# A check's product moved from VectorE to GpSimd in an eight-core graph kernel on Trainium2

## The chip, the cores and the metric

The kernel runs on all eight cores of one Trainium2 chip, each core with its own rows of the output. The metric is the time of one execution on the device in microseconds, that of the slowest core. Each core has TensorE (matrix products, PE in the profile), VectorE (DVE), ScalarE (ACT), GpSimd (POOL) and SyncE (SP, which here only issues transfers).

## The reference

Two layers over a graph of 2048 nodes with 512 features. The adjacency matrix is normalised, mostly zeros, symmetric, with a full diagonal.

```python
def _L0_gnn_ref(x, Coefficient2, A):      # A = adj
    adj = adjacent_mat((A + A.T) * 0.5)   # adds eye, scales by degree ** -0.5 on both sides
    y = Coefficient2 @ adj                # Coefficient2 = adj
    return y @ x
def _L1_gnn_ref(x, adj, W_seq, a1, a2, W_out, b_out):
    seq = (x @ W_seq).reshape(N, H, DH)                    # N 2048, H 16, DH 32
    scores = leaky_relu(score1[:, :, None] + score2[:, None, :], 0.2)
    scores = scores + (1.0 - adj)[None, :, :] * -65500.0
    attn = softmax(scores, axis=-1)
    hidden = einsum('hij,jhd->ihd', attn, seq).reshape(N, 512)
    return elu(hidden @ W_out + b_out)
x = layernorm(x + _L0_gnn_ref(x, adj, adj))
x = layernorm(x + _L1_gnn_ref(x, adj, ...))
```

## The kernel before, in words

Each core owns 256 of the 2048 rows, two blocks of 128. The matrix is taken to have a special form: every non-zero element is the product of the roots of two diagonal elements, and it is symmetric. Then 0/1 marks and a vector of roots stand for it, and few neighbours decide each softmax. The kernel computes by this short way, and beside it checks on the full matrix that the form holds. The verdict is the `flag`; where it is set, a general way (the `else` branches, not run here) computes everything again.

The stages are, with times of the profiled execution:
- to about 87 us: all 16 row blocks of `adj` come in once. VectorE makes marks (`mark`, L835, L837), ScalarE sums rows and leads v, GpSimd takes one power per block (L583), TensorE runs `late_unit` (L1323). VectorE's small operations of `diag_faults` (from L1022) stand in this stage.
- about 87 to 209 us: TensorE runs nine `kept_part` (L1337), each over 16 blocks, with parts of `mix` (L1416) between them, and transposes two gathered blocks of 128 rows (`turn_extra`, L1404). For each `kept_part` ScalarE takes the high part out of PSUM (`lead_z`, L665) and VectorE the rest (`rest_z`, L862). VectorE turns the transposed rows into marks (`mark_extra`, tile `e_cols`, L955). Near the end ScalarE and VectorE split `w_raw` (`w_hi` L723, `w_lo` L1086).
- about 209 to 249 us: the first normalisation, then features and scores of the chosen neighbours on TensorE.
- to the end: softmax over few slots, `weighted` (L1217, L1223), the product with W_out (`ht_hi` L744, `ht_lo` L1111), elu (`normed` L748, `res`), the second normalisation, the verdict (`mark_exact`, `choose_way`) and the stores.

The check runs beside all from 99 us on. The upper triangle is cut into 40 chunks of up to 512 columns (28 of 512, four each of 384, 256 and 128). For chunk `c` the rows of `adj` come into `a_part[c % 4]` and the same of `adj_t` into `t_part[c % 3]`. VectorE compares the two and counts differences (L962), then multiplies `a` by the own row's root and by the row of roots, `rs_row` (L966). The result is 0, or 1 where the form holds. ScalarE squares twice (L671, L673): (2t-1) squared, minus 1, squared, which is 0 for both, and sums it.

```python
nc.vector.scalar_tensor_tensor(out=a, in0=a, scalar=rs[:, k:k + 1], in1=rs_row[:, lo:hi],
                               op0=ALU.mult, op1=ALU.mult).then_inc(scaled, 1)       # L966
```

Order by hand: each engine runs its queue in the order in which it is written, and the 40 chunks are put into it in 14 groups, `checks(0)` to `checks(13)`, with 0, 2, 2, 3, 3, 4, 3, 4, 5, 4, 3, 3, 2, 2 chunks. VectorE and ScalarE each have `checks(g)` at fixed places between their other work. On VectorE: chunks 0 to 3 lie before `take_list` (which gives `list_ready`), group 4 (chunks 7 to 9) before the first three `mark_extra`, group 5 (chunks 10 to 13) before `rest_z(LATE + 3)` and the next three, group 10 (chunks 30 to 32) before `w_lo` and the last `rest_z(LATE + 8)`, groups 11 and 12 around `weighted`, group 13 after `ht_lo`. On ScalarE: group 5 before `lead_z(LATE + 3)`, group 10 before `lead_z(LATE + 8)`, groups 11 and 12 before `ht_hi`, group 13 before the exponentials.

SP's queue ties the loads to both engines. The load into `a_part` waits for the second square of four chunks before, the load into `t_part` behind it for the comparison of three chunks before:

```python
if c >= A_PARTS:
    sp.wait_ge(checked, c - A_PARTS + 1)
sp.dma_start(a_part[c % A_PARTS][:, 0:hi - lo], adj_b[k][:, lo:hi]).then_inc(...)    # L486
if c >= T_PARTS:
    sp.wait_ge(compared, c - T_PARTS + 1)
sp.dma_start(t_part[c % T_PARTS][:, 0:hi - lo], adj_tb[k][:, lo:hi]).then_inc(...)   # L489
```

GpSimd's queue in this time holds two indirect gathers of rows of `adj` (after `list_ready`), two of rows of x (after `mixed` reaches 2), four `rstd` of the first normalisation (L603) and two of the second (L608).

Of the kernel before, what the change touches and what calls it, by code (L numbers as in the profile page):

```python
# [9 lines left out]
ALU = mybir.AluOpType  # L10
ACT = mybir.ActivationFunctionType
# [3 lines left out]
P = 128  # L15
N = 2048
D = 512
NB = N // P
# [25 lines left out]
A_PARTS = 4  # L44
# [35 lines left out]
def graph_kernel(nc, x, adj, adj_t, adj_diag, w_seq, a1, a2, w_out, b_out, out):  # L80
# [7 lines left out]
    with ExitStack() as ctx:  # L88
# [33 lines left out]
        rs_row = at("rs_row", 168 * K, [P, N])  # L122
# [71 lines left out]
        def little(name, shape, dtype=F32, part="first"):  # L194
            size = mybir.dt.size(dtype)
            for s in shape[1:]:
                size *= s
            size += -size % 32
            used[part] += size
            return at(name, used[part] - size, shape, dtype)  # L200
# [54 lines left out]
        ssum = little("ssum", [P, OB, H], part="second")  # L255

        rs_less = little("rs_less", [P, OB])
        e_bank = [2, 5, 6, 2, 5, 6, 2, 6]
        chunks = [(k, lo, min(lo + CHUNK, N)) for k in range(NB) for lo in range(k * P, N, CHUNK)]
        NC = len(chunks)  # L260
# [293 lines left out]
        def _(pool):  # L554
# [33 lines left out]
            def fetch(dst, src, idx, done):  # L588
                nc.gpsimd.indirect_dma_start(out=dst, out_offset=None, in_=src, in_offset=bass.IndirectOffsetOnAxis(ap=idx, axis=0),
                                             bounds_check=N - 1, oob_is_err=False).then_inc(done, 16)  # L590

            pool.wait_ge(list_ready, 1)

            pool.wait_ge(block_done, 2)
            fetch(e_rows[0][:], adj, e_get[:, 0:1], e_in[0])
            fetch(e_rows[1][:], adj, e_get[:, 1:2], e_in[1])
            pool.wait_ge(mixed, 2)
            for e in range(EB):
                fetch(x_t[OB + e][:], x, e_get[:, e:e + 1], xe_in)

            def inv_std(path, i, u):
                pool.wait_ge(*path.var_ready(i + 1))
                nc.gpsimd.tensor_tensor(rstd[u][:], var_eps[u][:], exps[:, 0:1], ALU.pow).then_inc(path.rstd_ready.sem, 1)  # L603

            def tail(path):
                for b in range(OB):
                    pool.wait_ge(*path.tail_var(b + 1))
                    nc.gpsimd.tensor_tensor(rstd[b][:], var_eps[b][:], exps[:, 0:1], ALU.pow).then_inc(path.rstd_step.sem, 1)  # L608

            for n, i in enumerate(y_order):  # L610
                inv_std(near, n, i)
            tail(near)
            pool.wait_ge(flag_ready, 1)
            general = pool.value_load(flag[0:1, 0:1], min_val=0, max_val=1)
# [11 lines left out]
        def _(act):  # L626
# [40 lines left out]
            def check(c):  # L667
                k, lo, hi = chunks[c]
                t = a_part[c % A_PARTS][:, 0:hi - lo]
                act.wait_ge(scaled, c + 1)  # L670
                nc.scalar.activation(t, t, ACT.Square, scale=2.0, bias=exps[:, 2:3]).then_inc(squared, 1)  # L671
                act.wait_ge(squared, c + 1)
                nc.scalar.activation(t, t, ACT.Square, bias=exps[:, 2:3], accum_out=faults[:, NC + c:NC + c + 1]).then_inc(checked, 1)  # L673

# [153 lines left out]
        def _(dve):  # L828
# [128 lines left out]
            def check(c):  # L957
                k, lo, hi = chunks[c]
                a, t = a_part[c % A_PARTS][:, 0:hi - lo], t_part[c % T_PARTS][:, 0:hi - lo]
                dve.wait_ge(part_in[c % A_PARTS], 16 * (c // A_PARTS + 1))  # L960
                dve.wait_ge(turned_in[c % T_PARTS], 16 * (c // T_PARTS + 1))
                nc.vector.scalar_tensor_tensor(out=t, in0=a, scalar=1.0, in1=t, op0=ALU.mult, op1=ALU.not_equal,  # L962
                                               accum_out=faults[:, c:c + 1]).then_inc(compared, 1)
                if c == 0:
                    dve.wait_ge(rs_here, 16)
                nc.vector.scalar_tensor_tensor(out=a, in0=a, scalar=rs[:, k:k + 1], in1=rs_row[:, lo:hi],  # L966
                                               op0=ALU.mult, op1=ALU.mult).then_inc(scaled, 1)

            def checks(g):
                for c in range(first_of[g], first_of[g + 1]):  # L970
                    check(c)
# [49 lines left out]
            def diag_faults():  # L1021
                dve.wait_ge(sq_ready, 1)  # L1022
                off = faults[:, 2 * NC:2 * NC + NB]
                odd = faults[:, 2 * NC + NB:2 * NC + 2 * NB]
                pick(nc.vector.tensor_scalar(rs_less[:], rs_sq[:, 0:OB], -1.0, None, ALU.mult))
                pick(nc.vector.tensor_scalar(diag_hi[:], rs_sq[:], 1.0, None, ALU.add))
                pick(nc.vector.scalar_tensor_tensor(out=off, in0=rs_sq[:], scalar=1.0, in1=diag_hi[:].bitcast(F32), op0=ALU.add, op1=ALU.subtract))
                pick(nc.vector.tensor_tensor(off, off, diag_low[:], ALU.mult))
                pick(nc.vector.tensor_tensor(off, off, off, ALU.mult))
                pick(nc.vector.tensor_scalar(odd, diag_in[:], (1.0 - 1e-5) / N, None, ALU.is_lt))  # L1030
                pick(nc.vector.scalar_tensor_tensor(out=odd, in0=diag_in[:], scalar=1.0 + 1e-5, in1=odd, op0=ALU.is_gt, op1=ALU.add))
# [666 lines left out]
```

## Time and profile before

| | us |
|---|---|
| median of 3 runs | 280.96 |
| lowest, highest | 279.32, 281.53 |
| the profiled execution, its time | 279.7 |
| its span on the slowest core (core 1), first to last instruction | 277.9 |
| spans of all eight cores | 266.7 to 277.9 |

The profile is of core 1. Times in it count from the start of its span. "Busy" is the time in which an engine runs instructions; the idle time before an instruction is given in brackets with what released it, as the trace infers from the semaphores. A matrix product's end is modelled. The chain of waits is followed back from the last instruction.

### The profile page before, as it was taken

To read this page: it belongs to the slowest core of one execution; us is meant where nothing else is said; L and a number is where in the kernel's file an instruction comes from. 1 tells how busy PE (TensorE), PEld (TensorE's weight loads), DVE (VectorE), ACT (ScalarE), POOL (GpSimd) and SP (SyncE) were. 2 spreads that over 40 slices of the span, in tenths; PEclk is the share of its full clock that TensorE was granted. 3 is DMA by queue.
4 is the path that set the end of the run, shared out by engine and by line. 5 is a ranking of instruction groups with operands and counts; after the bars stand their busy time and mean duration, and the time that the engine had idled before them with its cause. 6 is when DMAs were issued, how large, how long until landed. Compare 5 with 4: busy or idle time off the path is not lost.

```text
span 277.9 us, 3083 instructions; the slowest of 8 cores (266.7 to 277.9 us)
## 1 busy us (share of the span) xinstructions
PE 216.6 (78%) x1035; PEld 178.7 (64%) x1035; DVE 174.9 (63%) x380; ACT 130.9 (47%) x241; POOL 23.4 (8%) x48
## 2 busy tenths in 40 slices
PE   0156988898778999998485999999919599995920
PEld 0144766777566888886364888887808499875810
DVE  1438899866997559640839495339397841199380
ACT  1538684779932350831654236435781145006700
POOL 7001010011210000300000001100001100000000
PEclk9997999999999999999886999999977957597995
DMA  4999997899930644498665717887847000005002
GB/s 143 282 324 333 347 323 286 297 259 320 295 121 0 183 131 104 114 286 294 111 179 155 159 67 128 230 284 207 238 82 269 2 0 0 2 0 151 0 13 76
DMA packets 19239, 47.22 MB, mean 170 GB/s; under 512 B 2176, under 2 KB 5264, under 8 KB 16784
## 3 DMA queue, kind: packets, MB, share of 16 engines
q1 hardware_dynamic: 17280, 41.44, 51.8%
q0 software_dynamic: 448, 2.62, 3.1%
q10 hardware_dynamic: 1488, 2.88, 2.9%
q8 instruction: 10, 0.16, 0.2%
q14 instruction: 13, 0.11, 0.1%
HBM read 46.41 MB, written 0.53 MB: 169 GB/s over the span
## 4 chain that ended last, share of the span: by engine, by line
DVE 31%; PE 23%; DMA 22%; ACT 12%; issue 8%; SPq 2%; POOL 0%; POOLq 0%; ACTq 0%; DVEq 0%
DMA t_part<-adj_t 16%; PE acc L1323 7%; PE acc L1337 6%; DMA a_ring<-adj 6%; DVE t_part L962 4%; DVE a_part L966 3%; ACT a_part L673 3%; ACT a_part L671 3%; ACT junk L631 3%; DVE v_lo L856 3%; DVE kept L837 3%; PE acc L1563 2%; DVE top_idx L869 2%; DVE top_val L866 2%; PE acc L1528 2%
## 5 line engine op out<-in xcount | busy, mean ns | idle before, releaser
L1323 PE MATMUL acc<-v_hi,late 128*128 128x512 f32 x112 | 47.1, 421 | 20.1 <-DVE v_lo L856 20.1
L1337 PE MATMUL acc<-v_hi,kept 128*128 128x512 f32 x144 | 57.8, 401 | 0.0
L1337 PE MATMUL acc<-v_lo,kept 128*128 128x512 f32 x144 | 57.0, 396 | 0.0
L671 ACT ACTIVATE a_part<-a_part,exps 128x512 f32<-128x512 f32 (+3 forms) x40 | 26.2, 655 | 57.1 <-DVE a_part L966 56.9
L1323 PE MATMUL acc<-v_lo,late 128*128 128x512 f32 x112 | 45.5, 406 | 0.0
L962 DVE SCALAR_TENSOR_TENSOR t_part<-a_part,t_part 128x512 f32<-128x512 f32 (+3 forms) x40 | 24.2, 605 | 26.4 <-DMA t_part<-adj_t 26.4
L1323 PEld LDWEIGHTS acc<-v_hi,late 128*128 128x128 f32 x112 | 22.2, 198 | 27.5 <-issue 22.9
L1337 PEld LDWEIGHTS acc<-v_hi,kept 128*128 128x128 f32 x144 | 27.7, 193 | 5.8
L1337 PEld LDWEIGHTS acc<-v_lo,kept 128*128 128x128 f32 x144 | 27.6, 192 | 5.7
L631 ACT ACTIVATE junk<-a_ring 128x2048 bf16<-128x2048 f32 x14 | 26.8, 1916 | 5.5 <-DMA a_ring<-adj 5.2
L673 ACT ACTIVATE a_part<-a_part,exps 128x512 f32<-128x512 f32 (+3 forms) x40 | 26.5, 662 | 1.3
L966 DVE SCALAR_TENSOR_TENSOR a_part<-a_part,rs,rs_row 128x512 f32<-128x512 f32 (+3 forms) x40 | 26.6, 666 | 0.0
L1323 PEld LDWEIGHTS acc<-v_lo,late 128*128 128x128 f32 x112 | 22.3, 199 | 4.5
L862 DVE SCALAR_TENSOR_TENSOR z_lo<-acc,w_z,z_hi 128x512 fp32r<-128x512 f32 x16 | 11.4, 747 | 14.5 <-ACT z_hi L665 14.3
L665 ACT ACTIVATE z_hi<-acc,w_z 128x512 fp32r<-128x512 f32 x16 | 10.3, 691 | 20.0 <-PE acc L1337 10.9
L837 DVE TENSOR_SCALAR kept<-a_ring 128x1152 fp32r<-128x1152 f32 x14 | 18.8, 1345 | 0.0
L1416 PE MATMUL acc<-z_hi,e_cols 128*128 128x512 f32 x32 | 13.3, 416 | 5.8 <-DVE z_lo L862 5.8
L856 DVE SCALAR_TENSOR_TENSOR v_lo<-x_tile,dinv_s,v_hi 128x512 fp32r<-128x512 f32 x16 | 12.0, 748 | 7.9 <-ACT v_hi L644 7.9
L1416 PE MATMUL acc<-z_hi,kept 128*128 128x512 f32 x32 | 14.1, 441 | 0.0
L583 POOL TENSOR_TENSOR dinv_s<-deg,exps 128x1 f32<-128x1 f32 x16 | 8.9, 558 | 58.8 <-ACT deg L636 58.8
L1416 PE MATMUL acc<-z_lo,kept 128*128 128x512 f32 x32 | 13.7, 427 | 0.0
L1416 PE MATMUL acc<-z_lo,e_cols 128*128 128x512 f32 x32 | 12.9, 404 | 0.0
(245 smaller groups left out, 339.2 us busy)
## 6 DMA issues: line engine op xcount, KB each, us to landing
a_ring<-adj SPq DMA_DIRECT2D x14, 1024.0 KB, 7.6
a_part<-adj SPq DMA_DIRECT2D x28, 256.0 KB, 5.6
t_part<-adj_t SPq DMA_DIRECT2D x28, 256.0 KB, 5.8
x_tile<-x SPq DMA_DIRECT2D x16, 256.0 KB, 6.7
own_rows<-adj SPq DMA_DIRECT2D x2, 1024.0 KB, 7.4
w_early<-w_seq SPq DMA_DIRECT2D x1, 1024.0 KB, 12.3
rs_row<-rs_flat SPq DMA_DIRECT2D x1, 1024.0 KB, 7.1
w_raw<-w_seq ACTq DMA_DIRECT2D x1, 1024.0 KB, 16.0
```

The source lines that it names most:

```text
L631: nc.scalar.activation(junk[:], rows_of(k)[:], ACT.Copy, accum_out=row_sums[:, k:k + 1]).then_inc(summed, 1)
L665: nc.scalar.activation(z_hi[j][:], acc[:, z_bank[n], :], ACT.Copy, scale=w_z[:, j:j + 1]).then_inc(zhi_ready, 1)
L671: nc.scalar.activation(t, t, ACT.Square, scale=2.0, bias=exps[:, 2:3]).then_inc(squared, 1)
L673: nc.scalar.activation(t, t, ACT.Square, bias=exps[:, 2:3], accum_out=faults[:, NC + c:NC + c + 1]).then_inc(checked, 1)
L837: nc.vector.tensor_scalar(kept[:, :, k, :], rows_of(k)[:, 0:SIDE].rearrange("p (j c) -> p j c", c=P), MARK, None, ALU.is_gt).then_inc(kept ...
L856: nc.vector.scalar_tensor_tensor(out=v_lo[:, k, :], in0=x_tile[k % 4][:], scalar=dinv_s[:, k:k + 1], in1=v_hi[:, k, :].bitcast(F32), op0=A ...
L862: nc.vector.scalar_tensor_tensor(out=z_lo[j][:], in0=acc[:, z_bank[n], :], scalar=w_z[:, j:j + 1], in1=z_hi[j][:].bitcast(F32), op0=ALU.mu ...
L962: nc.vector.scalar_tensor_tensor(out=t, in0=a, scalar=1.0, in1=t, op0=ALU.mult, op1=ALU.not_equal, accum_out=faults[:, c:c + 1]).then_inc( ...
L966: nc.vector.scalar_tensor_tensor(out=a, in0=a, scalar=rs[:, k:k + 1], in1=rs_row[:, lo:hi], op0=ALU.mult, op1=ALU.mult).then_inc(scaled, 1)
L1323: mm = nc.tensor.matmul(acc[:, j, :], late_cols(k)[:, j, :], v[:, k, :], start=(k == 0 and n == 0), stop=(k == NB - 1 and n == 1))
L1337: mm = nc.tensor.matmul(acc[:, bank, :], kept[:, j, k, :], v[:, k, :], start=(k == 0 and i == 0), stop=(k == NB - 1 and i == 1))
L1416: mm = nc.tensor.matmul(acc[:, y_bank[i], :], marks, z[:], start=(j == z_order[0] and n == 0), stop=(j == z_order[-1] and n == 1))
```

## The change

The product by the row of roots goes to GpSimd (a `tensor_tensor` on `a_part` and `rs_row`), which gets its own `checks` at four places of its queue. The own row's root is no longer multiplied in there: twice the root, `rs_twice`, is made once in `diag_faults` by VectorE, and is the scale of ScalarE's first square in place of the constant 2.0. VectorE keeps the comparison. The semaphores stay: `compared` now also releases GpSimd, `scaled` comes from GpSimd, and GpSimd waits for `rs_row` before chunk 0.

```diff
+        rs_twice = little("rs_twice", [P, NB])
...
@@ gpsimd
+            def checks(g, last=None):
+
+                for c in range(first_of[g], first_of[(last or g) + 1]):
+                    k, lo, hi = chunks[c]
+                    a = a_part[c % A_PARTS][:, 0:hi - lo]
+                    pool.wait_ge(compared, c + 1)
+                    if c == 0:
+                        pool.wait_ge(rs_here, 16)
+                    nc.gpsimd.tensor_tensor(a, a, rs_row[:, lo:hi], ALU.mult).then_inc(scaled, 1)
+
+            checks(0, 2)
             pool.wait_ge(list_ready, 1)
 
             pool.wait_ge(block_done, 2)
             fetch(e_rows[0][:], adj, e_get[:, 0:1], e_in[0])
             fetch(e_rows[1][:], adj, e_get[:, 1:2], e_in[1])
+            checks(3, 7)
             pool.wait_ge(mixed, 2)
...
+            checks(8, 10)
             for n, i in enumerate(y_order):
                 inv_std(near, n, i)
+            checks(11, 13)
             tail(near)
@@ scalar, check(c)
                 act.wait_ge(scaled, c + 1)
-                nc.scalar.activation(t, t, ACT.Square, scale=2.0, bias=exps[:, 2:3]).then_inc(squared, 1)
+                nc.scalar.activation(t, t, ACT.Square, scale=rs_twice[:, k:k + 1], bias=exps[:, 2:3]).then_inc(squared, 1)
@@ vector, check(c)
                                                accum_out=faults[:, c:c + 1]).then_inc(compared, 1)
-                if c == 0:
-                    dve.wait_ge(rs_here, 16)
-                nc.vector.scalar_tensor_tensor(out=a, in0=a, scalar=rs[:, k:k + 1], in1=rs_row[:, lo:hi],
-                                               op0=ALU.mult, op1=ALU.mult).then_inc(scaled, 1)
@@ vector, diag_faults
+                pick(nc.vector.tensor_scalar(rs_twice[:], rs[:], 2.0, None, ALU.mult))
```

## Rows read from the trace of the kernel before

**Rows 1.** The page's shares, then the chain's, by engine and by line.

```profile
PE 216.6 (78%) x1035; PEld 178.7 (64%) x1035; DVE 174.9 (63%) x380; ACT 130.9 (47%) x241; POOL 23.4 (8%) x48
...
DVE 31%; PE 23%; DMA 22%; ACT 12%; issue 8%; SPq 2%; POOL 0%; POOLq 0%; ACTq 0%; DVEq 0%
...
by line: DMA t_part<-adj_t 16.1%; issue 7.6%; PE acc L1323 6.6%; PE acc L1337 5.8%; DMA a_ring<-adj 5.5%; DVE t_part L962 3.7%; DVE a_part L966 3.4%; ACT a_part L673 3.3%; ACT a_part L671 2.9%; ACT junk L631 2.9%; DVE v_lo L856 2.6%; DVE ke
```

**Rows 2.** Busy time by stretch: span, engines' busy us (instructions), PE clock, DMA share, GB/s.

```profile
126.10:149.20 23.10, 13.84 (x66) 11.16 (x65) 11.85 (x26) 9.08 (x19) 0.00 (x0) 0.89 0.74 191
149.20:202.60 53.40, 53.26 (x232) 43.48 (x232) 32.26 (x82) 26.73 (x56) 2.22 (x2) 0.95 0.68 181
202.60:220.90 18.30, 9.46 (x37) 7.82 (x37) 15.35 (x32) 6.82 (x14) 2.66 (x4) 0.81 0.46 130
```

**Rows 3.** Timeline of TensorE, its stops: start us, us, operation, idle before.

```profile
135.97 0.41 PE L1404 MATMUL acc<-ident,e_rows 128*128 128x128 f32 x2 [3.62 <-DVE e_cols L955]
...
149.17 0.45 PE L1404 MATMUL acc<-ident,e_rows 128*128 128x128 f32 x1 [4.60 <-DVE e_cols L955]
...
208.30 0.80 PE L1416 MATMUL acc<-z_hi,e_cols 128*128 128x512 f32 x1 [5.76 <-DVE z_lo L862]
```

**Rows 4.** The chain of waits, one round from chunk 8: start us, us, what.

```profile
132.06 0.68 DVE a_part L966
...
132.76 0.73 ACT a_part L671
...
133.52 0.83 ACT a_part L673 x2
...
134.74 6.59 DMA t_part<-adj_t
```

**Rows 5.** Groups by form from 97 us on, VectorE and ScalarE.

```profile
L966 DVE SCALAR_TENSOR_TENSOR a_part<-a_part,rs,rs_row 128x512 f32<-128x512 f32 x28 | 20.9, 746 | 0.0
L962 DVE SCALAR_TENSOR_TENSOR t_part<-a_part,t_part 128x512 f32<-128x512 f32 x28 | 19.2, 685 | 21.7 <-DMA t_part<-adj_t 21.7
...
L673 ACT ACTIVATE a_part<-a_part,exps 128x512 f32<-128x512 f32 x28 | 20.3, 726 | 0.9
L671 ACT ACTIVATE a_part<-a_part,exps 128x512 f32<-128x512 f32 x28 | 20.2, 720 | 42.8 <-DVE a_part L966 42.5
```

**Rows 6.** Groups by form of GpSimd, whole span.

```profile
L583 POOL TENSOR_TENSOR dinv_s<-deg,exps 128x1 f32<-128x1 f32 x16 | 8.9, 558 | 58.8 <-ACT deg L636 58.8
L571 POOL TENSOR_TENSOR rs_first<-diag_low,exps 128x16 f32<-128x16 f32 x1 | 2.9, 2927 | 0.6 <-DVE diag_low L1011 0.6
...
L563 POOL TENSOR_SCALAR_AFFINE_SELECT ident<-ident 128x128 f32<-128x128 f32 x1 | 0.3, 284 | 0.2 <-POOL head_mask L561 0.2
...
L568 POOL TENSOR_SCALAR_AFFINE_SELECT head_mask<-head_mask 128x4 f32<-128x4 f32 x1 | 0.2, 189 | 0.1
```

**Rows 7.** Timelines of GpSimd and VectorE where both run, twice.

```profile
36.53 0.75 POOL L583 TENSOR_TENSOR dinv_s<-deg,exps 128x1 f32<-128x1 f32 x1 [3.30 <-ACT deg L636]
...
36.25 0.63 DVE L835 TENSOR_SCALAR late<-a_ring 128x896 fp32r<-128x896 f32 x1
...
68.63 0.61 POOL L583 TENSOR_TENSOR dinv_s<-deg,exps 128x1 f32<-128x1 f32 x1 [3.09 <-ACT deg L636]
...
68.51 0.34 DVE L845 SCALAR_TENSOR_TENSOR late<-ident,rs_sq,late 128x128 fp32r<-128x128 f32 x1
```

**Rows 8.** Timelines before the stop at 208 us: VectorE, ScalarE.

```profile
201.21 0.68 DVE L962 SCALAR_TENSOR_TENSOR t_part<-a_part,t_part 128x512 f32<-128x512 f32 x1
...
204.77 2.28 DVE L1086 TENSOR_TENSOR w_lo<-w_raw,w_hi 128x2048 fp32r<-128x2048 f32 x1
...
206.79 0.67 ACT L665 ACTIVATE z_hi<-acc,w_z 128x512 fp32r<-128x512 f32 x1
```

**Rows 9.** Timeline of the tail: TensorE's last transposes of `weighted`, ScalarE's `ht_hi`.

```profile
256.43 2.00 PE L1600 MATMUL acc<-pair_rows,weighted 128*128 128x128 f32 x16
...
258.78 1.05 ACT L744 CAST ht_hi<-acc 128x512 fp32r<-128x512 f32 x2
```

## The prediction, made before the changed kernel was run

> **What bounds the kernel now.** I first read the page's shares and its chain. TensorE is busy for 78% of the span of 277.9 us, yet the chain that ended last gives it only 23%, with 31% to VectorE, 22% to DMA and 12% to ScalarE [rows 1]. Then the busy times by stretch [rows 2]. From 149.2 to 202.6 us TensorE is busy 53.26 of 53.40 us: that stretch is its own. From 126.1 to 149.2 it is busy 13.84 of 23.10, and from 202.6 to 220.9 only 9.46 of 18.30. So the end is set where TensorE stops. Its timeline names the stops [rows 3]: 3.62 and 4.60 us for VectorE's `e_cols`, and 5.76 us for VectorE's last `z_lo`, both of which stand in VectorE's queue behind comparisons and products of `check`.
>
> The chain of waits through one round of `check` shows why they are late [rows 4]. A compared tile is multiplied by VectorE (0.68 us, from 132.06), squared twice by ScalarE (0.73 and 0.83 with its accumulator read), and only then does SP load the next rows of `adj` into that buffer and, behind it, of `adj_t`; they are there 6.59 us later. Chunk 8 thus releases chunk 12; ScalarE's lead of z stands behind chunk 13, `rest_z` behind that, `e_cols` behind that. The product is therefore a link of the chain, besides being VectorE's work.
>
> **The change, part by part.** *Taken from VectorE*: 40 products, 28 of them of 512 columns at 746 ns, of which about 0.67 us shows where they stand in a row. The comparison stays, 685 ns. ScalarE's squares (720 and 726 ns) stay too; a scale read from a tile instead of a constant I cost at nothing, since the row of the first square, which already reads its bias from a tile, differs by 6 ns from the second, and ScalarE's scaled copies keep their form [rows 5]. The bound is 40 x 0.02 us. The extra small operation for `rs_twice` is one of some 0.2 us before 26 us, on VectorE, where the first stage waits for transfers; 0 to 0.2, I take 0.
>
> *Put on GpSimd*: the same 40 products. No product of that width stands in the trace, so I bound it [rows 6]. A select of 128 columns takes 284 ns and one of 4 columns 189, so 0.77 ns per column and 0.58 us for 512, with one tile read: the low end. The power of 16 columns takes 2927 ns, 183 ns per column, or 94 us for 512: the high end, but a power is many steps, and forty of those would make milliseconds. The nearest row is the select, and a product reads two tiles where it reads one. I take twice the select, 1.1 us, 0.4 more than the piece on VectorE, and one more hand-over of 0.02 to 0.05 us: +0.45 us per link.
>
> The Trainium skill, "GPSIMD Engine Reference", section 3.1, has 4497 ns for a two-input add of 2048 columns; an estimate from it is 1.12 us for 512, and the sum by it would be the same.
>
> *A wait that is added.* Do the two engines work side by side? In two places a tiny GpSimd operation begins under a VectorE one [rows 7]. At 36.53 us it takes 0.75 us (the mean of this form is 558 ns, [rows 6]), and ends 0.40 us after VectorE's one-input operation does (36.25 + 0.63). At 68.63 us it takes 0.61 and ends 0.39 us after a VectorE operation with two SBUF inputs (68.51 + 0.34). So GpSimd is held by some VectorE operations. A held product starts after the comparison of the next chunk, 0.65 us later, so a link inside a burst costs 0.45 + 0.65 = 1.1 us; and a comparison may wait for a product in its turn. Below, "held" is that case and "free" the other.
>
> By the Trainium skill, "SBUF — State Buffer", section "SBUF: two separate sides", GpSimd and VectorE have a port pair in common, and a VectorE operation with two SBUF inputs and a GpSimd operation exclude each other for the whole instruction. The two delays agree with it on GpSimd's side; the other side no row shows. By the rule the held prices are the right ones, by its contrary the free ones.
>
> *What is behind GpSimd's new waits*: the two gathers of `adj` rows behind chunks 2 and 3, the gathers of x behind chunk 20, `rstd` behind chunks 32 and 39. VectorE makes `list_ready` after the same chunks and 1.3 us sooner, two products less; two GpSimd products take 2.2. So the first gather moves by -0.6 (free) to +0.5 (held). TensorE's next stop, for `e_cols` behind chunks 8 and 9, shrinks by two products, 1.3 us. But both are lost again: the 4.60 us stop behind them ends when chunks 12 and 13 are through ScalarE, not when TensorE comes.
>
> The sum, by stops:
> - The stop ending at 149.17. Two links are on its chain, chunk 8 (132.06) and chunk 12: held 2 x 1.1 = +2.2, free 2 x 0.45 = +0.9.
> - 149.2 to 202.6: TensorE hands the shift through. The chain of checks has three or so more single links, each 0.45, with an adverse burst of four perhaps 1.8 in all, but TensorE would be late as well, and the transfers are crowded there (DMA busy 0.68 of the whole stretch), so a later issue is partly a shorter queue. 0 to +1.8; I take 0.
> - The stop ending at 208.30 [rows 8]. Chunks 30 to 32 start at 201.21; VectorE's products (3 x 0.6 = 1.8 us) go, but ScalarE, with its pair of squares (1.49 us a chunk) was as late: it starts `z_hi` at 206.79, two short operations of VectorE's before `z_lo`. Free: the first product only, +0.5. Held: three comparisons (1.9), three products (3.1) and `w_lo` (2.28, two SBUF inputs) go one after another. If `w_lo` is before the last product that one starts 6.1 us after 201.21 and `z_hi` is 3.2 us late; if behind, 1.0. I take the middle, +2.1.
> - The tail [rows 9]. VectorE is at `weighted` up to 1.3 us sooner, but TensorE is done only 0.4 us before ScalarE begins `ht_hi` at 258.78, behind chunk 37, whose load waits for chunk 33's squares; then the first exponential stands behind the squares of chunk 39. Free +0.3, held +0.4 to +0.9, and -0.5 if GpSimd were quick. I take +0.7.
>
> 2.2 + 0 + 2.1 + 0.7 = +5.0 us. The profiled execution took 279.7 us (span 277.9 and 1.8 around it), so 284.7 against it; the median shown is 1.3 us above that one, 280.96, and I forecast 286.0.
>
> **Rivals.** *Free side by side*: +0.9, +0.7 between, +0.5, +0.3 = +2.4, so 283.4. For it: the trace shows VectorE holding GpSimd and nothing of VectorE being held, and the two delays on GpSimd are below 0.3 us each.
> *GpSimd as quick as VectorE, but ScalarE takes over*: at 0.58 us the links cost nothing; the freed 26 us of VectorE are cover, and only the tail gives 0.5: 280.5.
> *Faster*: the chain holds fifteen pieces of the product, 3.4% of the span or 9.4 us [rows 1]. Seven of them, 4.2 us, are followed by VectorE itself, three at 201.9 to 204.2 among them, and go without a successor if ScalarE can be ahead; with 0.4 from the other eight it makes 276.4. It decides from a GpSimd product at or below VectorE's 0.67 us and no holding. Against it: 1.49 us of ScalarE per chunk beside VectorE's 1.30, so the chain steps over to ScalarE.
> *All rounds pay*: some eight rounds at 1.1 us, +9: 290.
>
> **How the numbers follow.** Chances: the forecast 0.45, free 0.25, ScalarE takes over 0.13, faster 0.12, all rounds 0.05. The forecast's own range is 283 to 289 (its sum with +1.0 to +3.2 at the third stop, 0 to 1.8 at the second). With the rivals 279.5 to 290.0. About 1% is what a measurement can tell here: below 278.2 is faster, above 283.8 slower. Faster has 0.12; same has the ScalarE case, over half of free and a little of the forecast, 0.30; slower 0.58.
>
> **What would show it.** Right: GpSimd busy some 40 us more, at about 1.1 us per 512 columns, or longer where a comparison overlaps; the wait of ScalarE's first square now put to GpSimd; TensorE's stop before 149 and the one before 208 longer, the one near 134 shorter; VectorE's comparisons or `w_lo` longer than 0.69 and 2.28 us if held. Wrong: a GpSimd product below 0.7 us; a stop before 208 us that shrinks; or `e_cols` ready sooner although ScalarE is not.

## The result, and the profile after

The changed kernel takes 289.12 us (median of 4 runs, 288.52 to 290.92), the kernel before beside it 280.54 (4 runs, 279.32 to 281.53). The ratio is 1.0315, with a 95% interval of 1.0239 to 1.0391: 8.6 us slower. The forecast was 286.0, in a range of 279.5 to 290.0, with slower the likeliest. Some executions run slower as a whole, with one die (four of the cores) at a lower granted clock, and every ratio below is of the executions without that, while a time in us is the median over all, so the two can differ: beside the first four experiments the kernel before took 281.04 us over all of its executions and 276.62 over those that count for the ratio.

The page of the changed kernel, of its slowest core (core 2), answers to [rows 1]: busy time by engine, then the chain's shares by engine and by line.

```profile
PE 214.3 (74%) x1035; PEld 175.4 (61%) x1035; DVE 161.0 (56%) x341; ACT 135.1 (47%) x241; POOL 72.4 (25%) x88
...
PE 25%; DMA 23%; DVE 23%; ACT 11%; issue 6%; POOL 5%; SPq 3%; POOLq 0%; ACTq 0%; DVEq 0%
DMA t_part<-adj_t 18%; PE acc L1349 7%; PE acc L1335 6%; DMA a_ring<-adj 5%; POOL a_part L601 5%; ACT junk L646 3%; DVE t_part L977 3%; ACT a_part L686 3%; DVE v_lo L871 3%; DVE kept L852 3%; ACT a_part L688 2%; PE acc L1575 2%; PE acc L1428 2%; DVE top_idx L884 2%; DVE top_val L881 2%
```

GpSimd went from 23.4 to 72.4 us, the 40 products, but VectorE only from 174.9 to 161.0. The products' own durations were 26.7 us, part of it overlapping with their neighbours, and about 9 us came back: 5.0 in the comparisons, and 1.1 in each of three small operations (core 2 in both kernels). The groups by form, from 97 us on (the last figures are busy us, mean ns, and the idle time before with its releaser), show the largest part; they answer to [rows 5]:

```profile
L601 POOL TENSOR_TENSOR a_part<-a_part,rs_row 128x512 f32<-128x512 f32 x28 | 39.6, 1422 | 77.6 <-DVE t_part L977 77.6
L977 DVE SCALAR_TENSOR_TENSOR t_part<-a_part,t_part 128x512 f32<-128x512 f32 x28 | 23.5, 849 | 31.5 <-DMA t_part<-adj_t 31.2 <-issue 0.3
L686 ACT ACTIVATE a_part<-a_part,exps,rs_twice 128x512 f32<-128x512 f32 x28 | 22.8, 813 | 49.3 <-POOL a_part L601 49.2
L688 ACT ACTIVATE a_part<-a_part,exps 128x512 f32<-128x512 f32 x28 | 20.3, 724 | 0.9
```

The product takes 1422 ns on average (746 on VectorE before). The comparison, which the change leaves as it was, went from 685 to 849 ns. It is now held: where it begins under a product of GpSimd, it is done only after that product is (`idle_product` below shows that the products do this). ScalarE's first square went from 720 to 813 ns, while the second stayed at 724: a scale read from a tile, beside a bias read from a tile, is not free. ScalarE's wait has changed its releaser from VectorE to GpSimd.

One round of the chain of waits on core 1, beside [rows 4] (start us, us, what). The chain now goes through chunk 9, where it went through chunk 8:

```profile
134.90 1.33 DVE t_part L977 x2
...
136.30 1.28 POOL a_part L601
...
137.61 0.83 ACT a_part L686
...
138.46 0.83 ACT a_part L688 x2
...
139.30 0.33 SPq L487
139.67 5.40 DMA t_part<-adj_t
```

Where there was a product of 0.68 us there is one of 1.28, and the first square is 0.1 longer. The comparison ahead of it took 1.33 where 0.69 is its own time, as it ran under the product of chunk 8. These are the pieces that the change lengthens; the transfer behind them was shorter here, 5.40 us against 6.59.

Now the stops of TensorE, on core 1 as in [rows 3] (start us, us, operation, idle before in brackets):

```profile
129.88 0.30 PE L1416 MATMUL acc<-ident,e_rows 128*128 128x128 f32 x1 [4.12 <-DMA e_rows<-adj,e_get]
...
138.16 0.30 PE L1416 MATMUL acc<-ident,e_rows 128*128 128x128 f32 x1 [1.48 <-DVE e_cols L970]
...
152.20 0.45 PE L1416 MATMUL acc<-ident,e_rows 128*128 128x128 f32 x1 [7.05 <-DVE e_cols L970]
...
196.16 0.50 PE L1428 MATMUL acc<-z_hi,e_cols 128*128 128x512 f32 x1 [1.53 <-DVE z_lo L877]
...
215.97 0.79 PE L1428 MATMUL acc<-z_hi,e_cols 128*128 128x512 f32 x1 [8.59 <-DVE z_lo L877]
```

The stop that ended at 149.17 ends at 152.20, and the one that ended at 208.30 at 215.97; 7.67 us are lost on this core before the last mix. A stop of 1.53 us at 196.16 is new. The same three stretches as windows, to set beside [rows 2] (us, then busy us of PE, PEld, DVE, ACT, POOL; PE clock, DMA share, GB/s):

```profile
129.50:152.20 22.70, 13.79 (x65) 11.19 (x65) 8.87 (x20) 10.79 (x22) 7.22 (x6) 0.83 0.76 185
152.20:207.30 55.10, 53.57 (x232) 43.91 (x232) 27.20 (x66) 28.34 (x55) 22.96 (x19) 0.95 0.66 171
207.30:226.00 18.70, 9.49 (x37) 7.59 (x36) 14.07 (x23) 6.57 (x13) 7.28 (x6) 0.82 0.57 129
```

TensorE's own work in the middle stretch is the same, 53.57 us against 53.26, at the same granted clock of 0.95; what was added is idle time, 1.53 of the 1.7 us by which the stretch is longer.

The cores differ by several us, so I took the same stops from the timelines of all eight cores, in the profiled execution of each kernel. The table has the medians, in us. The first column is the end of the stop near 149 us, the next is the time from there to the beginning of the last stop and, of it, the idle time in stops over 0.3 us; then the last stop, and its end, where the last mix starts. The last column is from the start of VectorE's comparison of chunk 30 to the start of its last `z_lo`. The kernels below the second are the experiments.

```
                 stop ends   to last stop  (stops in it)  last stop   last mix   chunk 30 to z_lo
before            148.35        52.17         0.00          3.82       204.39         6.28
after             149.99        54.23         1.29          8.75       212.93         9.35
no_product        144.47        50.99         0.00          3.19       200.12         6.36
idle_product      146.13        50.81         0.00          5.17       202.12         7.34
scale_alone       147.82        52.92         0.19          5.42       205.70         6.50
last_on_vector    149.86        53.77         1.11          5.83       209.50         6.50
long_link         148.66        52.99         0.00          7.02       209.62         8.12
after_group10     149.75        52.52         0.00          3.18       205.56           -
```

From before to after, the median of the last mix comes 8.5 us later, and the median of the eight shifts is 9.6. Core by core the stop near 149 ends 2.4 us later (median of the eight shifts), the stretch behind it is 2.1 longer, 1.3 of this new stops, and the last stop is 5.2 longer. Behind it, to the end of the span, nothing clear is lost: the median span less the median last mix is 69.6 us before and 70.2 after, while the median of the eight distances is 69.3 before and 69.1 after. The experiments ran in four batches, each on a chip of its own, where the kernel before took 279.2 to 282.3 us by its medians. So a start time across kernels is good to 1 or 2 us, while a distance within a kernel, as in the last column, doesn't depend on that.

What sets the end of the last stop? The chain of waits of the kernel before, over the stretch in which its TensorE was never idle, core 1:

```profile
163.09 0.69 DVE t_part L962 x2
163.78 0.68 DVE a_part L966
...
167.93 8.51 DMA t_part<-adj_t
...
177.27 9.48 DMA t_part<-adj_t
...
186.84 0.70 DVE t_part L962 x2
187.54 0.67 DVE a_part L966
...
191.78 0.68 DVE a_part L966
...
195.41 5.73 DMA t_part<-adj_t
...
201.21 0.69 DVE t_part L962 x2
```

and the same of the kernel after, core 1:

```profile
166.57 0.69 DVE t_part L977 x2
...
167.34 3.39 POOL a_part L601 x2
...
172.82 10.04 DMA t_part<-adj_t
...
183.69 7.20 DMA t_part<-adj_t
...
191.76 1.30 POOL a_part L601
...
201.42 1.35 POOL a_part L601
...
205.73 0.70 DVE t_part L977 x2
...
206.50 6.37 POOL a_part L601 x3
```

From 163 us on, the chain that released the last mix ran through the checks already before the change: compare, product, squares, load, and again. TensorE's work ran beside it. In the changed kernel it runs the same way. Up to chunk 30 its pieces of product are longer on this core, 6.0 us against 2.0, and its transfers shorter, 21.0 against 23.7, so that the stretch from chunk 17 (163.09 and 166.57) to chunk 30 (201.21 and 205.73) grew by 1.0 us only; other cores lost up to 4.9. The last three products are 6.37 us of chain in one piece. Around them, on the slowest core (core 2), first VectorE and then GpSimd:

```profile
212.67 2.28 DVE L1098 TENSOR_TENSOR w_lo<-w_raw,w_hi 128x2048 fp32r<-128x2048 f32 x1
214.88 1.34 DVE L1099 TENSOR_TENSOR wa_lo<-wa,wa_hi 128x128 fp32r<-128x128 f32 x1
...
218.37 0.75 DVE L877 SCALAR_TENSOR_TENSOR z_lo<-acc,w_z,z_hi 128x512 fp32r<-128x512 f32 x1 [1.89 <-ACT z_hi L680]
```

```profile
212.82 3.25 POOL L601 TENSOR_TENSOR a_part<-a_part,rs_row 128x512 f32<-128x512 f32 x1 [0.63 <-DVE t_part L977]
```

The last product begins under `w_lo`, waits for all of it and ends at 216.07, 1.1 us after `w_lo` does: 3.25 us for 1.27 of work. On the other seven cores `w_lo` begins under the second product and takes 3.07 or 3.08 us itself, and the last product behind it takes 3.30 or 3.31. The last product holds VectorE in its turn: `wa_lo`, of 128 columns, takes 1.34 us, 0.28 before. `z_lo` stands behind ScalarE's squares and `z_hi`, and TensorE behind `z_lo`. This is the order that the forecast had as its worse bound, `w_lo` before the last product.

### The profile page after: what moved, and what is told of

Its sections match the earlier page's. It is cut to its first block, busy times and chain, and to the rows that moved or that the text cites. A ratio compares the mean times of both kernels' runs of the same rounds, so it can differ in the third digit from the quotient of the medians.

```text
span 287.8 us, 3085 instructions; the slowest of 8 cores (278.0 to 287.8 us)
## 1 busy us (share of the span) xinstructions
PE 214.3 (74%) x1035; PEld 175.4 (61%) x1035; DVE 161.0 (56%) x341; ACT 135.1 (47%) x241; POOL 72.4 (25%) x88
## 4 chain that ended last, share of the span: by engine, by line
PE 25%; DMA 23%; DVE 23%; ACT 11%; issue 6%; POOL 5%; SPq 3%; POOLq 0%; ACTq 0%; DVEq 0%
DMA t_part<-adj_t 18%; PE acc L1349 7%; PE acc L1335 6%; DMA a_ring<-adj 5%; POOL a_part L601 5%; ACT junk L646 3%; DVE t_part L977 3%; ACT a_part L686 3%; DVE v_lo L871 3%; DVE kept L852 3%; ACT a_part L688 2%; PE acc L1575 2%; PE acc L1428 2%; DVE top_idx L884 2%; DVE top_val L881 2%
## 5 line engine op out<-in xcount | busy, mean ns | idle before, releaser
L601 POOL TENSOR_TENSOR a_part<-a_part,rs_row 128x512 f32<-128x512 f32 (+3 forms) x40 | 48.9, 1235 | 118.2 <-DVE t_part L977 118.2
L686 ACT ACTIVATE a_part<-a_part,exps,rs_twice 128x512 f32<-128x512 f32 (+3 forms) x40 | 29.9, 747 | 66.7 <-POOL a_part L601 66.6
L977 DVE SCALAR_TENSOR_TENSOR t_part<-a_part,t_part 128x512 f32<-128x512 f32 (+3 forms) x40 | 28.5, 733 | 40.6 <-DMA t_part<-adj_t 40.3
L688 ACT ACTIVATE a_part<-a_part,exps 128x512 f32<-128x512 f32 (+3 forms) x40 | 26.4, 659 | 1.3
L1416 PE MATMUL acc<-ident,e_rows 128*128 128x128 f32 x32 | 5.4, 333 | 14.1 <-DVE e_cols L970 10.5
L1428 PEld LDWEIGHTS acc<-z_hi,e_cols 128*128 128x128 f32 x32 | 6.2, 195 | 13.5 <-DVE z_lo L877 12.3
L1416 PEld LDWEIGHTS acc<-ident,e_rows 128*128 128x128 f32 x32 | 4.5, 170 | 15.3 <-issue 15.3
```

The source lines that it names most:

```text
L601: nc.gpsimd.tensor_tensor(a, a, rs_row[:, lo:hi], ALU.mult).then_inc(scaled, 1)
L686: nc.scalar.activation(t, t, ACT.Square, scale=rs_twice[:, k:k + 1], bias=exps[:, 2:3]).then_inc(squared, 1)
L1428: mm = nc.tensor.matmul(acc[:, y_bank[i], :], marks, z[:], start=(j == z_order[0] and n == 0), stop=(j == z_order[-1] and n == 1))
```

## The experiments

Two theories were to be told apart. By the first the loss is the length of the link: each round compare, product, squares, load is longer, whatever the engines do to one another. By the second it is the holding: VectorE and GpSimd stop each other where both read SBUF, the core's memory in which the tiles lie.

**No product at all.** The changed kernel without its 40 products; ScalarE squares behind the comparison. It leaves out the product, and its limit is set so high that the verdict says nothing of the form.

```diff
-EXACT = 4e-10
+EXACT = 1e30
-            checks(0, 2)
...
-                act.wait_ge(scaled, c + 1)
+                act.wait_ge(compared, c + 1)
```

> Leaves out the 40 products and so the meaning of the squares and of the verdict; ScalarE waits for the comparison. Both theories, held (the two engines exclude each other and the link is longer) and link only (GpSimd's product is longer than VectorE's, side by side is free): below the kernel before, since each link of the chain is 0.67 us shorter and nothing is held; about 275 us, 273 to 278. If the checks were not what sets the stops, it would be at 280 to 281.

Measured: 275.13 us as expected, but a ratio to before of 0.9963 (0.9855 to 1.0071). By the ratio no gain is shown; by the table the last mix comes 4.3 us sooner than before, and from the comparison of chunk 0 to that of chunk 30 it takes 93.2 us where it took 96.4 (medians of the cores).

**Products that nobody waits for.** As above, but GpSimd makes 40 products of the same size on constant parts of `rs_row`, at the same times. The link is as short as without a product; only the holding is there.

```diff
-                    nc.gpsimd.tensor_tensor(a, a, rs_row[:, lo:hi], ALU.mult).then_inc(scaled, 1)
+                    if c >= 1:
+                        pool.wait_ge(scaled, c)
+                    nc.gpsimd.tensor_tensor(rs_row[:, 0:hi - lo], rs_row[:, CHUNK:CHUNK + hi - lo], rs_row[:, 2 * CHUNK:2 * CHUNK + hi - lo], ALU.mult).then_inc(scaled, 1)
```

> As no_product, but GpSimd takes 40 products of the same sizes on data that nobody reads, each after its comparison; ScalarE does not wait for them. Held: comparisons in bursts and w_lo's short follower wait up to 1.3 us each, so 3 to 5 us above no_product, with VectorE's comparisons of 512 columns above 0.8 us in the mean. Link only: within 1 us of no_product, comparisons at 0.69.

Measured: 276.15 us, ratio 0.9953 (0.9839 to 1.0068). The groups by form of the comparison from 97 us on, without a product:

```profile
L973 DVE SCALAR_TENSOR_TENSOR t_part<-a_part,t_part 128x512 f32<-128x512 f32 x28 | 19.0, 689 | 32.0 <-DMA t_part<-adj_t 31.7 <-issue 0.3
```

with idle products:

```profile
L979 DVE SCALAR_TENSOR_TENSOR t_part<-a_part,t_part 128x512 f32<-128x512 f32 x28 | 23.0, 834 | 27.9 <-DMA t_part<-adj_t 27.9
```

and VectorE's timeline with idle products, core 6:

```profile
199.75 3.07 DVE L1100 TENSOR_TENSOR w_lo<-w_raw,w_hi 128x2048 fp32r<-128x2048 f32 x1
202.75 1.35 DVE L1101 TENSOR_TENSOR wa_lo<-wa,wa_hi 128x128 fp32r<-128x128 f32 x1
```

So the holding is real and is made by GpSimd's reads alone: the comparison is at 834 ns as in the changed kernel, `w_lo` at 3.07 us and `wa_lo` at 1.35. But up to the last mix it costs 2.0 us (202.12 against 200.12), of which 1.0 is between chunk 30 and `z_lo`, and not the 3 to 5 us expected for the whole. The ratios are 0.9953 and 0.9963, with intervals of 1.1% to each side, so a cost of some us isn't excluded by them alone. Between the comparisons of chunk 0 and chunk 30 the medians of the cores are 93.3 us with idle products and 93.2 without, though the cores spread over 7 us; from chunk 12 to chunk 17, where they spread less, they are 19.9 and 18.9. Holding off the path is cheap here; the second theory alone doesn't carry 8.6 us.

**The scale from the tile, alone.** The kernel before, with `rs_twice` as ScalarE's scale and VectorE's product by the row of roots only.

```diff
-                nc.scalar.activation(t, t, ACT.Square, scale=2.0, bias=exps[:, 2:3]).then_inc(squared, 1)
+                nc.scalar.activation(t, t, ACT.Square, scale=rs_twice[:, k:k + 1], bias=exps[:, 2:3]).then_inc(squared, 1)
...
-                nc.vector.scalar_tensor_tensor(out=a, in0=a, scalar=rs[:, k:k + 1], in1=rs_row[:, lo:hi],
-                                               op0=ALU.mult, op1=ALU.mult).then_inc(scaled, 1)
+                nc.vector.tensor_tensor(a, a, rs_row[:, lo:hi], ALU.mult).then_inc(scaled, 1)
```

> The kernel before, with rs_twice as the scale of the first square, and VectorE's product by the row of roots alone. ScalarE's first square goes from 720 to 813 ns as in the changed kernel; on eight or ten links that is +0.8 to +1 us, so 281.3. If the scale from a tile carried the loss, it would be at 284 or above; if the product without the pointer scalar is cheaper, some of it comes back.

Measured: 282.32 us, ratio 1.0167 (1.0024 to 1.0310). The groups by form, of the first square and of VectorE's product:

```profile
L672 ACT ACTIVATE a_part<-a_part,exps,rs_twice 128x512 f32<-128x512 f32 x28 | 22.7, 810 | 43.2 <-DVE a_part L967 43.1
L967 DVE TENSOR_TENSOR a_part<-a_part,rs_row 128x512 f32<-128x512 f32 x28 | 19.2, 687 | 0.0
```

The square takes 90 ns more, and the product without the own row's root 59 ns less (687 against 746), so the link is hardly longer than before. The interval keeps above 1, just; the table has 1.3 us up to the last mix. The size is thus open between 0.2% and 3.1%, and only the smaller end agrees with the rows. This kernel is of one batch with the two above, on one chip: from `no_product` to it, a link of some 0.7 us is added, and the last mix comes 5.6 us later, the ratio 0.020 higher (5.6 us again, of 280), though the intervals of the two just touch. It also adds that work to VectorE, so it isn't purely a delay.

**The last three products back on VectorE.** The changed kernel, with the products of chunks 30 to 32 made by VectorE. They are the ones around `w_lo`.

```diff
+        on_vector = [30, 31, 32]
@@ gpsimd, checks
+                    if c in on_vector:
+                        continue
@@ vector, check(c), behind the comparison
+                if c in on_vector:
+                    nc.vector.tensor_tensor(a, a, rs_row[:, lo:hi], ALU.mult).then_inc(scaled_v, 1)
```

> The changed kernel, with the products of chunks 30 to 32 back on VectorE (root still in ScalarE's scale). Held: the stretch from chunk 30's comparison to the last z_lo, 9.4 us in the changed kernel, comes back to 6.3 to 6.6, and the whole is near 286. Link only: one link of 0.6 us is saved, 288.5.

Measured: 286.29 us, ratio 1.0318 (1.0194 to 1.0441). The distance from chunk 30 to `z_lo` falls from 9.35 to 6.50 us, within 0.3 of the kernel before, and the last stop from 8.75 to 5.83. That some 3 us are lost at this place is shown. The whole time doesn't show them: the ratio is that of the changed kernel, with an interval of 1.2% to each side.

**`w_lo` behind the last `z_lo`.** The changed kernel with `w_lo` and `wa_lo` moved behind `rest_z(LATE + 8)`, so that the last product isn't held.

```diff
             checks(10)
+            less_diag(0)
+            rest_z(LATE + 8)
             dve.wait_ge(wsplit_hi, 2)
             nc.vector.tensor_tensor(w_part[1][:], ...)
             nc.vector.tensor_tensor(wa_part[1][:], ...)
-            less_diag(0)
-            rest_z(LATE + 8)
```

> The changed kernel, with VectorE's w_lo and wa_lo behind the last rest_z instead of in front of it. Held: the last product (3.25 us beside w_lo) takes 1.3, so the stretch from chunk 30 to the last z_lo goes from 9.35 (median of the cores) to about 7.4; w_lo then stands before the first normalisation and gives 1 us back, so 288. Link only: the stretch stays at 9.3, and the whole is at 290.

Measured: 288.15 us, ratio 1.0240 (1.0149 to 1.0330). VectorE's timeline on core 1:

```profile
207.23 0.75 DVE L877 SCALAR_TENSOR_TENSOR z_lo<-acc,w_z,z_hi 128x512 fp32r<-128x512 f32 x1 [3.64 <-ACT z_hi L680]
207.90 2.28 DVE L1100 TENSOR_TENSOR w_lo<-w_raw,w_hi 128x2048 fp32r<-128x2048 f32 x1
```

On all eight cores chunk 30 to `z_lo` is 7.48 to 7.60 us, as expected if held: 1.85 less than in the changed kernel. The three products, unheld by `w_lo`, still cost 1.2 more than on VectorE before. The ratio is 0.0075 lower, which the two intervals don't separate.

**The early products back on VectorE.** As `last_on_vector`, with chunks 7 to 13.

```diff
+        on_vector = [*range(7, 14)]
```

> The changed kernel, with the products of chunks 7 to 13 back on VectorE. Both theories: chunk 12 to chunk 17 back to the 20.9 us of the kernel before (23.0 in the changed one), and the whole 2 us under the changed kernel, 287. If the stop before 150 us is covered by what follows, no change: 289.

Measured: 286.87 us beside 279.23, without an interval, so nothing is drawn from the time. The profiled execution does have the expected distance from chunk 12 to chunk 17: 21.0 us by the median of the cores, 20.9 in the kernel before and 22.9 in the changed one.

**A longer link and nothing else.** The kernel before, with a ScalarE copy of `a_part` onto itself ahead of the first square. No GpSimd, no held VectorE.

```diff
+                nc.scalar.copy(t, t).then_inc(squared, 1)
+                act.wait_ge(squared, 2 * c + 1)
```

> The kernel before, with one more ScalarE copy of 0.62 to 0.7 us between product and first square: a link longer by about what GpSimd's product adds (1.27 against 0.67, and 0.1 for the scale), with nothing held. Link only: all of the loss is there, 288 to 291, and chunk 17 to chunk 30 takes 39 us in place of 35.3. Held: less than two thirds of it, 283 to 286, and chunk 30 to z_lo no more than 1.5 us longer.

Measured: 287.66 us, ratio 1.0209 (1.0122 to 1.0297). The copy by form, from 97 us on, and the last stop, in TensorE's timeline, both on core 7:

```profile
L671 ACT COPY a_part<-a_part 128x512 f32<-128x512 f32 x28 | 17.1, 611 | 28.5 <-DVE a_part L968 28.4
```

```profile
212.90 0.79 PE L1418 MATMUL acc<-z_hi,e_cols 128*128 128x512 f32 x1 [7.58 <-DVE z_lo L864]
```

A link of 0.61 us, on another engine, costs 5.9 us of 280 (2.09%), two thirds of what the change costs, and makes TensorE's last stop 7.02 us where it was 3.82. It also loads ScalarE with 611 ns a chunk, so it isn't purely a delay. The change's link is longer by 1.27 - 0.68 for the product and 0.09 for the scale, about the same 0.7. Its time lies between what the two theories expected, 283 to 286 and 288 to 291. A distance within one kernel doesn't depend on the chip it ran on, and the comparisons of chunk 0 and chunk 30 give one: by the medians of the cores 96.4 us before, 100.9 with the copy and 103.4 in the changed kernel (the cores of one kernel spread over 6 to 10 us). The copy thus has 4.5 of the 6.9 us. From chunk 12 to chunk 17, where the spread is under 3 us, it has all of it, 23.0 against 22.9. So the first theory has the larger part, as far as a copy on ScalarE stands for a delay.

**Moving the checks ahead of the last stop.** If the last stop is checks that stand before `lead_z` and `rest_z`, then a group less in front of them should shorten it, with the change and without. Group 10 goes behind the last `z_lo`, on both engines (and on GpSimd behind `rstd`, in the second kernel).

```diff
             rest_z(LATE + 7)
-            checks(10)
             dve.wait_ge(wsplit_hi, 2)
...
+            checks(10)
             dve.wait_ge(near_scored, 1)
```

Of the kernel before:

> The kernel before, with group 10 (chunks 30 to 32) moved on both engines from in front of the last z to the place where VectorE and ScalarE wait 8 and 12 us for the scores. If the stops come from the place of the checks in the queues: TensorE's stop of 5.8 us before the last mix goes to under 1 us, and the whole is near 276. If the time comes back in front of weighted, 280 to 281.

Measured: 277.99 us beside 279.23, from 273.63 to 282.10, without an interval. Its last stop is gone on two cores and 0.5 to 3.5 us long on the six others, where under 1 us was expected. The two executions that would count for a ratio, 273.63 and 274.78, lie below all eleven of the kernel before (277.11 to 280.94), so this move may well help without the change too. Of the changed kernel:

> The changed kernel with group 10 moved, on all three engines, behind the last z to the waits for the scores, as in group10_later. If GpSimd's products cost through the place of the checks in front of the last z: TensorE's stop there, 8.6 to 9.7 us in the changed kernel, falls to 2 to 4 us (the check chain still makes group 9 late), and the whole comes from 289 to about 283. If the cost were spread over VectorE's whole work, it would stay above 286.

Measured: 282.13 us, ratio 1.0100 (1.0034 to 1.0166). Against the change's 1.0315 the intervals are apart: 2.15% or 6.0 us come back by the place of three chunks. TensorE's timeline, core 0:

```profile
210.54 0.51 PE L1428 MATMUL acc<-z_hi,e_cols 128*128 128x512 f32 x1 [3.44 <-DVE z_lo L877]
```

Its last stop is 3.18 us by the median, 8.75 in the changed kernel: 5.6 us, about the gain. This shows what the checks in front of the last mix cost in the changed kernel. It doesn't show how much of the change's 8.6 us is in them, since the same move may have gained a like amount in the kernel before.

**The marks ahead of chunks 12 and 13.** The kernel before with group 10 later and, on VectorE, six of the eight `mark_extra` moved forward: marks 0 to 2 behind chunk 7 (they were behind chunk 9), marks 3 to 5 behind chunk 11, then chunks 12 and 13, then `rest_z(LATE + 3)`.

```diff
-            checks(4)
+            check(7)
             for g in range(3):
                 mark_extra(g)
-            checks(5)
-            rest_z(LATE + 3)
+            for c in range(8, 12):
+                check(c)
             for g in range(3, 6):
                 mark_extra(g)
+            for c in range(12, 14):
+                check(c)
+            rest_z(LATE + 3)
```

> group10_later, with VectorE's e_cols 0 to 2 in front of chunk 8 and e_cols 3 to 5 in front of chunk 12, so that TensorE's stops near 134 and 147 us no longer wait for loads of the check. If the stops come from that place alone: both go from 3.6 and 4.6 to under 1.5 us, and the whole is at 268 to 273, below the kernel before. If the checks' loads then make the later z late instead, 275 to 278, with the stops at 190 to 210 us longer than in group10_later.

Measured: 275.44 us (12 runs), ratio 0.9841 (0.9786 to 0.9896): 1.6% under the kernel before, the lowest ratio of this study, though not the 268 to 273 us expected. The last two marks stay behind group 6, and one stop is left for them in TensorE's timeline, 3.5 to 8.5 us over the cores, here on core 0:

```profile
146.00 0.79 PE L1419 MATMUL acc<-z_hi,e_cols 128*128 128x512 f32 x1 [5.11 <-DVE e_cols L955]
```

With those two marks ahead of group 6 as well, in the kernel before and in the changed one:

```diff
             rest_z(LATE + 3)
-            checks(6)
             for g in range(6, 8):
                 mark_extra(g)
+            checks(6)
```

> marks_first, with e_cols 6 and 7 also ahead of group 6 (chunks 14 to 16), directly behind the rest_z that follows chunk 13. The one stop that marks_first has near 150 us (5.1 to 8.5 us on seven cores) waits for these two; three chunks less in front of it make it 3 to 5 us, and the whole 272 to 275. If the load of the next chunks is then the bound, the stop moves to 190 to 210 us and the whole stays at 275.

> The same order with the product on GpSimd (the changed kernel otherwise). If a longer link and held operations cost only through checks that stand in front of TensorE's next work: 1 to 3 us above marks_all_first, near 276 to 278. If GpSimd's product cost 8.6 us wherever it stands: 282 or above.

Measured: 277.61 us, ratio 0.9920 (0.9868 to 0.9971), and 282.56, ratio 1.0128 (0.9737 to 1.0518). The first is faster than before and not better than `marks_first`; 272 to 275 us were expected. Its stop for `e_cols` shrank only to 3.5 us (median of the cores), a wait for `pair_any` of 1.7 to 4.3 us came behind it, and five cores stop for `z_lo` near 200. The second, by its median, is 5 us above the first, where 1 to 3 were expected. So the move to GpSimd seems to cost there too, with the checks out of these places; its interval is too wide to say more.

## Why the prediction was right, and where it was wrong

The direction and the reason (a link of the chain of checks made longer, not the load of an engine) were right. The amount was 5.0 us forecast against 8.6. The result, 289.12, is in the range of 279.5 to 290.0, but just above the forecast's own range of 283 to 289; it is inside only by the rival that was given 0.05, which is luck. (The lower end of the own range doesn't follow from its terms either: 280.96 + 2.2 + 0 + 1.0 + 0.7 is 284.9.)

- *The product on GpSimd.* 1.1 us was taken; standing free it is 1.27 to 1.29, on average 1.42. By the Trainium skill, "GPSIMD Engine Reference", section 3.1, a two-input add of 2048 columns takes 4497 ns, from which the estimate for 512 was 1.12 us; the trace has 0.15 more.
- *The scale at nothing.* Wrong by 0.09 us a round (813 against 720 ns, 810 in `scale_alone`). The rows that I argued from showed a bias from a tile, not a scale with it.
- *Held or free.* Held was right, in both directions: 849 ns for the comparison and 3.25 us for a product under `w_lo`. The idle products show that the holding by itself is worth little, 2.0 us up to the last mix and nothing visible in the whole time. It cost clearly where the held product was on the chain, 1.85 us by `wlo_later`.
- *The stop near 134 shortens by 1.3 us.* It didn't: on core 1 it ends at 138.16 where it was 135.97, and the median over the cores is 0.6 later. On core 1 it is short (1.48) because the stop for the gathered rows before it grew from 1.04 to 4.12. As forecast, nothing came of it further on.
- *The stop ending at 149.17, +2.2.* The number is right, +2.4 by the median of the eight cores, but the place is so only by half. From the comparison of chunk 8 to the end of the stop the time grew by 1.1 us (16.8 to 17.9 by the medians; on core 1 by 0.8), where the two links were to give 2.2. The rest is there before chunk 8, whose comparison comes 1.0 us later by the median of the shifts and 2.2 later on core 1. The sum had no term for the rounds up to chunk 8, so that the number agrees is in part luck.
- *149.2 to 202.6, taken as 0, at most 1.8.* This is the step that failed. VectorE's comparisons show it: from chunk 17 to chunk 30 it took 35.3 us before and 39.1 after (medians of the eight cores), so the checks lost 3.8 us there (3.0 by the median of the eight shifts, which go from 1.0 to 4.9). The text took TensorE's 53.26 busy of 53.40 us for what sets the end of the stretch. But the stretch ends in a stop on every core, so TensorE had slack behind it, and the chain of waits before the change runs through the checks from 163 us on. TensorE's part grew by only 2.1, 1.3 of it new stops; the rest appears as a longer last stop. `long_link` has 1.7 of the 3.8 in the same stretch. What the other 2 are is open: loads that come later in a crowded time, held products, or the spread between executions, as `wlo_later`, whose order is the changed kernel's up to chunk 32, has 37.6 us there.
- *The stop ending at 208.30, +2.1, the middle of +1.0 and +3.2.* From chunk 30 to `z_lo` it is +3.1, the worse bound, on the condition that the text had for it: `w_lo` starts before the last product. `w_lo` moved away gives 1.85 of it back, the products moved away 2.85. The stop itself grew by 5.2, since it also takes in what the stretch before had lost.
- *The tail, +0.7.* Between -0.3 and +0.7 behind the last mix: -0.3 by the median of the eight shifts, +0.7 by the difference of the two median spans. It isn't shown.

So +2.4, +3.8, +3.1 and about 0 stand where the text had +2.2, 0, +2.1 and +0.7. These medians don't add up exactly to the 8.5 us by which the last mix is late, as they are taken term by term, and the time from the end of the first stop to chunk 17, 0.7 us longer by the medians, is in none of them.

Of the rivals, "all rounds pay", given 0.05, comes nearest: eight rounds at 1.1, +9. `long_link` supports its idea: at 0.61 us per round its 5.9 us are nine to ten rounds. "Free side by side" fell with the first row of the comparison, and "faster" with the product at 1.27 us.

## What to carry to other kernels

Before a stretch is put down to the engine that is busy in it, look at what follows: where that engine then stops, the stretch isn't its own, and the chain of waits over that stretch has to be read, each round of it, not one as an example. Work that is moved to a slower engine is priced by the link and the rounds that it is in, not by the load that it takes away; no run here shows a gain from the freed time of VectorE, while the place of three chunks in the queues was worth 6 us in the changed kernel. And where two engines hold each other, look for the long operation (here `w_lo`) in front of the product that someone waits for.

## What the runs showed of the hardware

- A GpSimd product holds small VectorE operations for about its whole length. In the changed kernel's groups by form:

```profile
L1009 DVE TENSOR_SCALAR pair_slot<-pair_got_vals,node_own 128x6 f32<-128x6 f32 x1 | 1.3, 1286 | 0.0
...
L964 DVE TENSOR_TENSOR e_put_f<-e_put_f,e_idx 128x2 f32<-128x2 f32 x1 | 1.2, 1222 | 0.0
```

  Before, on the same core, they took 0.23 and 0.16 us. The first has one tensor input, with its scalar read from a column of a tile; the forecast named only operations with two inputs in SBUF, though its own row at 36.25 us was one with a single tensor input. By the Trainium skill, "SBUF — State Buffer", section "SBUF: two separate sides", whichever of the two starts first has the port pair for its whole instruction. The 1.22 us for two columns agree, and so does the last product, which ends 1.1 us after `w_lo`.
- ScalarE's first square with both scale and bias from tiles takes 93 ns more than with the bias alone (813 against 720 ns for 512 columns).
